# Laplace attention stage: tanh gates, the query bias as a matrix product, one multiply on another engine

### What is the reference?

```python
def laplacian_attn_fn(x):
    mu, std = math.sqrt(0.5), math.sqrt(0.25 * math.pi)
    return (1.0 + jax.lax.erf((x - mu) / (std * math.sqrt(2.0)))) * 0.5
qk = silu(x @ wqk + bqk)
q = qk * gamma[0] + beta[0]
k = qk * gamma[1] + beta[1]
v = silu(x @ wv + bv)
sim = jnp.einsum('bid,bjd->bij', q, k) / S + rel_pos_bias(S, rel_bias, DIM_QK ** 0.5)[None]
attn = jnp.where(causal_mask[None], 0.0, laplacian_attn_fn(sim))
return jnp.einsum('bij,bjd->bid', attn, v)
```

### What was edited?

Both sigmoids become tanh(u/2), since sigmoid(u) = (1 + tanh(u/2))/2; the 1 is added in the VectorE operation that multiplies, and the factors of a half go into the scales `gb[:, 0:2]` and into the last step of the weights (0.5 g + 0.25 in place of g + 0.5). The bias of the queries, which ScalarE and VectorE each added before, is added once in PSUM by a product of the bias row (one partition) with ones. gelu times the inverse moves from VectorE to a new program of GpSimd, after the layer norm of the batch two ahead. The bias row is loaded by a late DMA into the first 128 places of the row buffer.

```diff
-def experts_pool(pool, nc, m, s, f, stage):
+def laplace_pool(pool, nc, m, s, f, stage):
+    def phi(b):
+        g = f.g[:, b[1] % 2, :]
+        pool.wait_ge(f.inverses, count(b, 1, 1))
+        pool.tensor_tensor(g, g, f.inverse[:, b[1] % 2, :], ALU.mult).then_inc(f.phis, 1)
     normalise(pool, nc, m, s, (0, 1), stage)
     with pool.Fori(0, BATCHES // 2 - 1) as loop:
-        for n in range(2, 4):
-            normalise(pool, nc, m, s, (loop, n), stage)
+        for n in range(2):
+            normalise(pool, nc, m, s, (loop, n + 2), stage)
+            phi((loop, n))
+    phi((0, BATCHES - 2))
     front_inverses(pool, m, f.ahead)
+    phi((0, BATCHES - 1))
...
# laplace_tensor
+    pe.wait_ge(f.skewed, 32)
-            pe.matmul(m.bank[2][:, :], f.wqk[:, :], xt, start=True, stop=True).then_inc(f.shared, 1)
+            pe.matmul(m.bank[2][:, :], f.wqk[:, :], xt, start=True, stop=False)
+            pe.matmul(m.bank[2][:, :], f.bqk, m.ones[0:1, :].unsqueeze(1).to_broadcast([1, TILES, P]), start=False, stop=True).then_inc(f.shared, 1)
...
# laplace_scalar
-            act.activation(f.sq[:, :], m.bank[2][:, :], ACT.Sigmoid, bias=f.bqk[:, :]).then_inc(f.gates, 1)
+            act.activation(f.sq[:, :], m.bank[2][:, :], ACT.Tanh, scale=0.5).then_inc(f.gates, 1)
-            act.activation(f.sv[:, h, :], f.vb[:, h, :], ACT.Sigmoid).then_inc(f.value_gates, 1)
+            act.activation(f.sv[:, h, :], f.vb[:, h, :], ACT.Tanh, scale=0.5).then_inc(f.value_gates, 1)
...
# laplace_vector
-    dve.wait_ge(f.skewed, 16)
+    dve.wait_ge(f.skewed, 32)
+    dve.wait_ge(f.row_kept, 2)
-            dve.wait_ge(f.inverses, count(late, 1, 1))
-            dve.tensor_tensor(g, g, f.inverse[:, late[1] % 2, :], ALU.mult).then_inc(f.phis, 1)
-            steps.done(dve.scalar_tensor_tensor(f.qk[:, :], m.bank[2][:, :], f.bqk[:, :], f.sq[:, :], ALU.add, ALU.mult))
+            steps.done(dve.scalar_tensor_tensor(f.qk[:, :], f.sq[:, :], 1.0, m.bank[2][:, :], ALU.add, ALU.mult))
-            dve.tensor_tensor(f.v[:, h, :], f.vb[:, h, :], f.sv[:, h, :], ALU.mult).then_inc(f.values_made, 1)
+            dve.scalar_tensor_tensor(f.v[:, h, :], f.sv[:, h, :], 1.0, f.vb[:, h, :], ALU.add, ALU.mult).then_inc(f.values_made, 1)
-            dve.tensor_scalar(f.p[:, :], g, 0.5, None, ALU.add).then_inc(f.weights, 1)
+            dve.tensor_scalar(f.p[:, :], g, 0.5, 0.25, ALU.mult, ALU.add).then_inc(f.weights, 1)
...
# set-up
+    f.bqk = row[0:1, 0:P]
+        dve.tensor_scalar(f.gb[:, 0:2], f.gb[:, 0:2], 0.5, None, ALU.mult).then_inc(f.row_kept, 1)
+        sp.dma_start(f.bqk, a["bqk"].rearrange("p o -> o p")).then_inc(f.skewed, 16)
```

More of the change, by code:

```diff
@@ L2063, in laplace_constants @@
         sem("lap_" + n) for n in "signs absolutes phis halves inverses ahead_steps scalar_steps".split())
-    f.wqk, f.wv, f.bqk, f.gb = sb("wqk", [P, P]), sb("wv", [P, P]), sb("bqk", [P, 1]), sb("gb", [P, 4])
+    f.wqk, f.wv, f.gb = sb("wqk", [P, P]), sb("wv", [P, P]), sb("gb", [P, 4])
     f.bv, f.toeplitz, f.causal = sb("bv", [P, S]), sb("toeplitz", [P, S]), sb("causal", [P, P])
     buckets, table, row = sb("buckets", [32, WINDOW]), sb("table", [32, 1]), sb("bias_row", [1, WINDOW])
-    loads += [(f.wqk[:, :], a["wqk"]), (f.wv[:, :], a["wv"]), (f.bqk[:, :], a["bqk"]), (f.gb[:, :], a["gb"]),
+    loads += [(f.wqk[:, :], a["wqk"]), (f.wv[:, :], a["wv"]), (f.gb[:, :], a["gb"]),
               (f.bv[:, :], a["bv"].partition_broadcast(P)), (f.causal[:, :], a["causal"]),
               (buckets[:, :], a["buckets"]), (table[:, :], a["table"])]
+    f.bqk = row[0:1, 0:P]
     scratch = nc.dram_tensor("bias_rows", (P * WINDOW,), F32)
@@ L2456, in build @@
                 laplace_buffers(into(own), lap)
-                plans[stages.index(LAPLACE)] = (lap, laplace_tensor, laplace_scalar, laplace_vector, experts_pool)
+                plans[stages.index(LAPLACE)] = (lap, laplace_tensor, laplace_scalar, laplace_vector, laplace_pool)
         for n, kind in enumerate(stages):
```

### What does the profiler show before the change?

The page is one execution under the profiler, slowest core; times in us unless marked ns, Lnnn a source line. Parts: engine busy times, 40 slices in busy tenths (PEclk is TensorE's granted clock), DMA queues, the critical chain, the costliest instruction groups (busy, mean ns, idle before and its releaser), DMA issues. The chain is left out here.

```text
span 2067.4 us, 28314 instructions
## 1 busy us (share of the span) xinstructions
PE 1669.8 (81%) x8632; PEld 974.7 (47%) x8632; DVE 1583.5 (77%) x3206; ACT 1074.4 (52%) x1980; POOL 1014.0 (49%) x841
## 2 busy tenths in 40 slices
PE   4535985899999997894558897988988987986897
PEld 2324981232333232793437774444443443434795
DVE  6996557888888884454787656899899999998665
ACT  4441652466666676463883454545544544532363
POOL 5643781222112103474323664567667667573756
PEclk9665995899999999797788898998999999897999
DMA  9803224233333310133001440000000000000253
GB/s 251 100 0 43 74 72 89 39 41 49 48 48 41 42 17 19 52 95 104 0 0 52 121 118 23 1 0 1 1 0 0 0 0 0 0 1 0 71 150 103
DMA packets 132624, 96.44 MB, mean 47 GB/s; under 512 B 15368, under 2 KB 124976, under 8 KB 132368
## 3 DMA queue, kind: packets, MB, share of 16 engines
q1 hardware_dynamic: 121360, 72.02, 17.9%
q0 software_dynamic: 11136, 22.86, 3.5%
HBM read 37.87 MB, written 37.24 MB: 36 GB/s over the span
## 5 line engine op out<-in xcount | busy, mean ns | idle before, releaser
L2019 POOL TENSOR_TENSOR m_hc<-m_state,bc 128x512 f32<-128x512 f32 x256 | 352.5, 1378 | 205.7 <-DVE m_state L1948 205.6
L1370 DVE TENSOR_REDUCE maxima<-banks 128x1 f32<-128x512 f32 x512 | 319.9, 680 | 33.2 <-PE banks L1207 32.0
L1323 ACT ACTIVATE h_p<-banks 128x512 f32<-128x512 f32 x512 | 274.4, 598 | 110.0 <-PE banks L1215 108.2
L1948 DVE TENSOR_TENSOR_SCAN m_state<-banks,m_drive 128x512 f32<-128x512 f32 x256 | 310.5, 1213 | 25.2 <-ACT banks L1871 23.3
L1871 ACT ACTIVATE banks<-banks,rates 128x512 f32<-128x512 f32 x256 | 168.6, 661 | 302.0 <-PE banks L1706 301.3
L525 ACT ACTIVATE hid<-banks,slot 128x128 f32<-128x128 f32 x616 | 182.0, 367 | 102.5 <-PE banks L421 99.6
L1207 PE MATMUL banks<-ks,qs 128*128 128x512 bf16 x512 | 205.6, 405 | 34.9 <-DMA qs<-nothing 22.3
L421 PE MATMUL banks<-xt,slot 128*128 128x128 f32 x1232 | 183.8, 287 | 13.4 <-issue 9.4
L1215 PE MATMUL banks<-qs,ks 128*128 128x512 bf16 x512 | 190.5, 381 | 3.1 <-DMA qs<-h_less 1.4
L1942 DVE TENSOR_TENSOR m_drive<-banks,bc 128x512 f32<-128x512 f32 x256 | 171.6, 670 | 7.8 <-PE banks L1698 7.4
L429 PE MATMUL banks<-slot,hid 128*128 128x128 f32 x1232 | 175.9, 280 | 1.2 <-ACT hid L525 1.2
(11 more groups left out here) (557 smaller groups left out, 3309.1 us busy)
## 6 DMA issues: line engine op xcount, KB each, us to landing
qs<-part SPq DMA_DIRECT2D x144, 64.0 KB
ks<-part SPq DMA_DIRECT2D x144, 64.0 KB
xg<-sorted_x SPq DMA_DIRECT2D x28, 256.0 KB
sorted_y<-ys SPq DMA_DIRECT2D x28, 256.0 KB
xg<-rows SPq DMA_DIRECT2D x20, 258.0 KB
t1w<-in_t1w SPq DMA_DIRECT2D x16, 256.0 KB, 5.7
yg<-home SPq DMA_DIRECT2D x16, 256.0 KB
sorted_x<-zeros SPq DMA_DIRECT2D x2, 1984.0 KB, 10.1
```

Of the source, the lines that this page charges most:

```text
L1323: act.activation(f.p[:, slot % 2, j, :], m.bank[5 + item % SHIFTED_BANKS][:, :], ACT.Exp, scale=1.0 / math.sqrt(HD)).then_inc(f.exps, 1)
L1370: dve.reduce_max(f.maxima[:, tile, head:head + 1], m.bank[bank][:, :], AX_X).then_inc(f.ring_read, 1)
L1948: dve.tensor_tensor_scan(f.state[:, n % 4, :], m.bank[2 + n % 2][:, :], f.drive[:, n % 4, :], 0.0, ALU.mult, ALU.add).then_inc(f.states, 1)
L2019: pool.tensor_tensor(f.hc[:, n % 8, :], f.state[:, n % 4, :], f.bc[:, now[1] % 2, 1, :], ALU.mult).then_inc(f.weighed, 1)
```

### How long did it take before?

| | |
|---|---|
| median of 3 runs | 2068.15 us (2066.84 to 2068.87) |
| profiled execution, its own time | 2069.14 us |
| its span in the profile | 2067.4 us |
| mean granted TensorE clock | 0.888 of full speed |
| PE busy over the span | 1669.8 us (81%) |
| DVE busy | 1583.5 us (77%) |
| ACT busy | 1074.4 us (52%) |
| POOL busy | 1014.0 us (49%) |

### What did the forecast say?

The prediction took a Laplace round of about 15.5 us as a ring through all the busy engines. About +6 us in the rounds and -1.5 at the end sum to +4.5, so 2072.5 us, range 2065 to 2077.

### What happened to the run time?

Run time stayed within half a per cent, up by 0.30%.

The changed kernel took 2075.55 us (2072.77 to 2076.86, 8 runs) against 2068.97 us for the kernel before (8 runs with it): 6.6 us longer, a ratio of 1.0030 with a 95% interval of 1.0019 to 1.0041. The profiled execution took 2076.72 us at a span of 2074.9 us.

A forecast was written before the change was run, and what follows sets the result against it.

The forecast's parts named there:

- The multiply that left VectorE's queue: Laplace rounds: VectorE could start the value bias up to 1.46 us earlier, but TensorE's added product leaves a 0.2 us gain.
- The warning that GpSimd's multiply would hold up VectorE's clamp: Laplace rounds: GpSimd's multiply beside VectorE's clamp would lengthen rounds; no size given.
- About +6 us: Laplace rounds: loss of 2.0 us in the first, 0.4 second, 1.5 to 2.0 third, 0.8 in each of two later.
- the saved table load gives nothing: Laplace stage: the saved load wins no time, since ScalarE is not last before its gate.
- a term that the prediction had right: Third Laplace round: where TensorE was already last, the whole bias product is added, 1.5 to 2.0 us.
- The rounds with little slack: Two later Laplace rounds, each forecast to lose 0.8 us to the bias product.
- The end of the stage: Last batch: GpSimd's multiply takes 2.6 us, and the subtraction starts at 1092.2 rather than 1093.8, -1.5 us.
- The other side: TensorE held at higher clock, scores 0.5 and outputs 0.6 us shorter: about 2063 us; faster by over 0.2% given 0.13.

### Why was the prediction right, and where its terms were off?

The prediction was a small loss, 2072.5 us in a range of 2065 to 2077; 2075.55 us was measured. The direction and the mechanism hold. The forecast lay 4.4 us above the 2068.15 us of then, and the measured loss is 6.6.

**The main cause.** The query bias became a product on TensorE in front of the value projection, and the value bias on VectorE, behind which ScalarE's gelu, logarithm and exponential wait, comes later for it. The product costs 13.3 us: without it, all else kept, the kernel took 2062.22 us in place of 2075.55. The larger part of it is the place and not the work: issued behind the value projection, the same product gave 2066.35 us, 9.2 us less than ahead of it. In single traces the shares are closer, the stage being 6.1 us shorter with the product behind the values and 11.6 without it. And the product alone, added to the kernel before, gave 2077.57 us against 2069.31. The granted clock of the stage moved along (0.72 with the product ahead, 0.77 behind, 0.78 without), and how much of these times came by way of the clock no run separates.

**The multiply that left VectorE's queue.** The prediction said that VectorE would be 1.46 us earlier at the value bias and gain only 0.2, since the projections would be through only then. That TensorE takes the gain away was right. VectorE waited 18.2 us for TensorE there in the stage, 5.7 before; with the multiply back on VectorE and the product kept, the program took 2076.68 us against 2075.55, and a steady round 16.17 us against 16.16. A gain of 0.2 us over before is seen in the fourth round only, and the mean round from the fourth to the eighth is longer, 16.16 us against 15.54. With the product behind the values or gone the rounds are shorter than before, 15.26 and 14.96 us. There the move and the saved table load act together, and no run takes them apart. The warning that GpSimd's multiply would hold up VectorE's clamp came true (1.31 us for 0.83), but these rounds did not shorten when it was taken back.

**The rounds.** "About +6 us" up to the last rounds: the value bias of the eighth round came 6.0 us later. That the sum agrees so well is luck, for the parts differ. The first round lost 2.3 us (2.0 forecast), the second 1.1 (0.4), the third 0.3 (1.5 to 2.0), the five others 2.3 together (1.6).

**The third round, and the step that failed: the saved table load gives nothing.** (A table load is ScalarE fetching the tables of another function.) Eight of 31 loads of the stage fell away. For the seven that stood before the gate of the queries (the ones that the prediction looked at) that holds within 0.2 us: the gate of the values started 0.72 to 0.90 us behind the start of the value bias before, and 0.72 or 0.73 after. The eighth was not looked at. It stood before gelu in the second round, where tanh and gelu now ran with no load between them. ScalarE's rows there, before:

```profile
975.68 1.28 ACT L1576 ACT_TABLE_LOAD   x1
...
984.46 1.25 ACT L1583 ACTIVATE lap_size<-lap_y 128x1280 f32<-128x1280 f32 x1
```

And after:

```profile
981.35 0.63 ACT L1579 ACTIVATE lap_sv<-lap_vb 128x512 f32<-128x512 f32 x1 [1.22 <-DVE lap_vb L1624]
...
981.89 1.25 ACT L1585 ACTIVATE lap_g<-lap_size 128x1280 f32<-128x1280 f32 x1
...
989.36 1.25 ACT L1592 ACTIVATE lap_size<-lap_y 128x1280 f32<-128x1280 f32 x1
```

A load is 1.28 us, and this one stood between the value bias and the absolute values: from one to the end of the other it took 9.98 us against 11.40 before. That gave back most of what the product at low clock cost in the third round, 1.7 us (6.06 us from the absolute values to the value bias, 4.37 before), a term that the prediction had right. The Trainium skill ("ScalarE: Activation LUTs", section "Table sets: the hidden batching unit") lists tanh in the set of the exponential, and the traces agree, since the tanh behind an exponential had no load; that one set served tanh and gelu is seen only in the second round. Its figure for a load there is about 2.7 us, of which its section "What ACT_TABLE_LOAD costs" gives about 1283 ns to the load itself and about 1380 ns to a drain. The rows show the load, 1.28 us, and no such drain: gelu started 1.30 us behind the start of its load before (976.98 against 975.68 us).

**The rounds with little slack.** The loss there was 1.1 us in the fifth and 0.9 in the eighth, 0.8 forecast. They are the rounds whose transpositions stand in TensorE's queue behind output products that ran partly at low clock (3.15 and 2.87 us against 2.40 at high clock). In the fifth round these took 3.07 us before as well, but there TensorE was not last at the value bias and nothing was lost.

**The end of the stage.** A gain of 1.5 us was forecast, 0.64 was measured from the inverse to the subtraction. The forecast's own terms do not quite meet: an inverse ready at 1089.3 and a multiply of 2.6 us give 1091.9 us, not 1092.2. GpSimd's multiply took 2.91 us, not 2.6, and VectorE's sixteen front operations (the routing of the next stage) beside it took 6.93 us, not 4.18, so that the residual addition, which stands ahead of the subtraction in VectorE's queue, began only at 1101.27 us, 0.26 us behind the end of the multiply.

**What lies outside the stage.** The prediction put the whole loss into the stage. In the traces the stage is 5.3 us longer; the remaining 1.3 us of the 6.6 between the medians have no cause that a run shows.

**The other side.** The strongest way to a gain was that the extra product would hold TensorE at its high clock. The opposite is seen: the granted clock of the stage fell from 0.76 to 0.72, and without the product it was 0.78. With the same product behind the value projection it was 0.77, so the added work alone did not lower it.

### What carries over to other kernels?

Work moved to another engine is free only if nobody waits for what stands behind it in that engine's queue: ask which instruction is next in the queue and who waits for it, and issue the addition behind the one that is awaited first. A product with one row of weights is no small product. And an engine relieved on a chain gains no more than the distance to the next engine that arrives at the same point: here 1.46 us of work taken off VectorE left the mean steady round as it was (16.16 us against 16.17) while TensorE came last.

### What did the runs show of the hardware?

The bias product has one partition of weights and took as long as one with 128: 1.12 us for the pair of passes over 512 columns, 2.07 at low clock, beside 1.12 and 2.07 for the projection. The Trainium skill ("TensorE: Matmul & The Clock Gate", section "Why this matters for your kernels") says that a single product with 32 rows takes the time of one with 128, and the trace agrees for one row.

Beside GpSimd's multiply of two SBUF tensors, VectorE's clamp (one SBUF input and scalar operands) ended late, at 1.31 us in place of 0.83 in six of eight rounds, and one front operation of 0.34 us took 3.09 (the last row has the shortest, median and longest of 32 in ns):

```profile
1037.83 2.90 POOL L996 TENSOR_TENSOR lap_g<-lap_g,lap_inverse 128x1280 f32<-128x1280 f32 x1 [6.26 <-ACT lap_inverse L1588]
...
1040.11 1.31 DVE L1662 TENSOR_SCALAR lap_size<-lap_size 128x1280 f32<-128x1280 f32 x1 [2.92 <-ACT lap_size L1592]
...
L592 DVE TENSOR_SCALAR front_xn<-x,front2mean,front2rstd x32: 333/340/3086, 1094.4 to 1899.3; 128x128 f32<-128x128 f32 x32
```

The clamp ended 0.69 us behind the end of the multiply, about its own length, as if it had begun only then. The Trainium skill ("GPSIMD Engine Reference", section "Specifications") says that the two engines share SBUF interfaces, with contention where VectorE is in a two-port mode or reads two SBUF inputs; the held-up operations in the trace agree, though no row shows the mode that they ran in. In the rounds its cost lay in slack, as the kernel with the multiply back on VectorE was no faster (2076.68 us against 2075.55); in the last batch the front operation of 3.09 us put off the residual addition.

The granted clock of the stage went with the place of the product more than with TensorE's work: 0.70 to 0.72 in the three kernels with the product ahead of the values, 0.77 with the same product behind them, 0.78 without it and 0.76 before. Which is cause and which effect, no run settles.
